# Score tiles, buffers and tail of the last attention layer, rearranged

## The edit

Scores go by halves: for one half m of the channels, both sequences at once, in eight matmuls of 32 rows by 64 columns, into four banks (256 columns of each), with keys masked in four copies and not eight and without the zero-padded queries. The mask is added in two instructions of 512 columns, and one reduction of 1024 columns takes the maxima. Scores are made three halves ahead, where it was three units, and `sc` and `pT` are used with eight buffers. The two output tiles and their sums have two banks as before, in another layout; the transposed stream, the queries and the projected output share bank 7. Of the values' sums, one matmul now takes 128 columns. In ScalarE's slots the evictions of stream and queries come ahead of the exponentials. The output bias is added to the residual by POOL in the MLP stage. Centring and scaling by the deviation move to one ScalarE activation, gamma and beta to POOL, with two more small POOL operations for its bias. The copies of the values become transfers.

```diff
-        k3z = sb("k3z", [P, SLOTS, BT, KVH, S])
+        k3z = sb("k3z", [P, SLOTS, BT, GROUPS, S])
...
-        b_s3 = (bank[2], bank[3])
-        b_o3 = (bank[6], bank[5])
+        moments3_made, rstd3_steps = sems("moments3_made", SLOTS), sems("rstd3_steps", SLOTS)
+        nmax3_made, rsum3_made = sems("nmax3_made", HALVES), sems("rsum3_made", SLOTS)
+        stats3_made, normed3_made, scaled = (sems(n, SLOTS) for n in ("stats3_made", "normed3_made", "scaled"))
+
+        b_s3 = psum[:, 0:QUARTERS, 0:H]
+        b_p3T, b_x3T, b_q3, b_end3 = bank[4], bank[7], bank[7], bank[7]
+        b_o3, b_sum3 = (bank[5][:, 0:H], bank[6][:, 0:H]), (bank[5][:, H:2 * H], bank[6][:, H:2 * H])
+        x3o = hT
...
+                def load_values3(i, u):
+                    if not is_first(i):
+                        sp.wait_ge(o3_made[u], i)
+                    sp.dma_start(v3z[:, u, :, :, :, :], v3[:, bass.ds(BT * (SLOTS * i + u), BT), :, :, :]).then_inc(v3z_in[u], 16)
...
+                def keys3(i, u):
+                    if not is_first(i):
+                        pool.wait_ge(s3_made[KT * u + KT - 1], i)
+                    for b in range(BT):
+                        last = nc.gpsimd.tensor_tensor(k3z[:, u, b, :, :], spread(k3T[:, SLOTS * i + u, b, :], 1, GROUPS),
+                                                       spread(four_mask[:, :], 2, S), ALU.mult)
+                    last.then_inc(k3z_made[u], 1)
...
                 def deviation3(i, u):
                     pool.wait_ge(moments3_made[u], i + 1)
-                    nc.gpsimd.tensor_tensor(rstd3[:, u:u + 1], moments3[:, u, 1:2], l3_eps[:, :], ALU.add).then_inc(with_eps3[u], 1)
-                    pool.wait_ge(with_eps3[u], i + 1)
+                    nc.gpsimd.tensor_tensor(rstd3[:, u:u + 1], moments3[:, u, 1:2], l3_eps[:, :], ALU.add).then_inc(rstd3_steps[u], 1)
+                    pool.wait_ge(rstd3_steps[u], 4 * i + 1)
                     nc.gpsimd.tensor_tensor(rstd3[:, u:u + 1], rstd3[:, u:u + 1], rsqrt_power[:, 0:1], ALU.pow)\
-                        .then_inc(rstd3_made[u], 1)
+                        .then_inc(rstd3_steps[u], 1)
+                    pool.wait_ge(rstd3_steps[u], 4 * i + 2)
+                    nc.gpsimd.tensor_tensor(less_mean[:, u:u + 1], moments3[:, u, 0:1], rstd3[:, u:u + 1], ALU.mult)\
+                        .then_inc(rstd3_steps[u], 1)
+                    pool.wait_ge(rstd3_steps[u], 4 * i + 3)
+                    nc.gpsimd.tensor_tensor(less_mean[:, u:u + 1], zeros[:, :], less_mean[:, u:u + 1], ALU.subtract)\
+                        .then_inc(rstd3_steps[u], 1)
+
+                def deliver3(i, u):
+                    pool.wait_ge(normed3_made[u], i + 1)
+                    if not is_first(i):
+                        pool.wait_ge(stored[u], 16 * i)
+                    nc.gpsimd.tensor_tensor(result[:, u, :], normed3[:, u, :], l3_gamma[:, :], ALU.mult).then_inc(scaled[u], 1)
+                    pool.wait_ge(scaled[u], i + 1)
+                    nc.gpsimd.tensor_tensor(result[:, u, :], result[:, u, :], l3_beta[:, :], ALU.add).then_inc(result_made[u], 1)
 
                 def less_max3(i, k):
-                    pool.wait_ge(nmax3_made[k % UT], reached(i, k))
-                    s = sc[:, k % UT, :, :].rearrange("p h (g n) -> p (h g) n", g=2)
-                    nc.gpsimd.tensor_tensor(s, s, spread(nmax[:, k % UT, :], 2, S), ALU.add).then_inc(s3_less_max[k % UT], 1)
+                    h, p = k // 2, k % 2
+                    pool.wait_ge(nmax3_made[h], i + 1)
+                    s = sc[:, k, :, :].rearrange("p r (g n) -> p (r g) n", g=2)
+                    nc.gpsimd.tensor_tensor(s, s, spread(nmax[:, h, p * KVH:(p + 1) * KVH], 2, S), ALU.add)\
+                        .then_inc(s3_less_max[k % UT], 1)
 
                 def slot3(i, k):
                     after = not is_last(i)
+                    if k + 5 < UNITS:
+                        less_max3(i, k + 5)
+                    elif after:
+                        less_max3(i + 1, k + 5 - UNITS)
+                    if after and k == 0:
+                        keys3(i + 1, 0)
                     if k == 0 and not is_first(i):
-                        values3(i, 1)
-                    if k + AHEAD < UNITS:
-                        less_max3(i, k + AHEAD)
-                    elif after:
-                        less_max3(i + 1, k + AHEAD - UNITS)
-                    if after and k == 1:
-                        keys3(i + 1, 0)
-                    if k == 3 and not is_first(i):
+                        deviation3(i - 1, 0)
+                    if k == 2 and not is_first(i):
+                        deliver3(i - 1, 0)
+                    if after and k == 4:
+                        keys3(i + 1, 1)
+                    if k == 4 and not is_first(i):
                         deviation3(i - 1, 1)
-                    if after and k == 4:
-                        values3(i + 1, 0)
-                    if after and k == 5:
-                        keys3(i + 1, 1)
-                    if k == 7:
-                        deviation3(i, 0)
+                    if k == 6 and not is_first(i):
+                        deliver3(i - 1, 1)
 
...
                 def turn_stream3(i, u):
                     pe.wait_ge(x3_in[u], 16 * (i + 1))
                     if u or not is_first(i):
-                        pe.wait_ge(x3T_kept[1 - u], i + u)
+                        pe.wait_ge(q3_kept[1 - u], i + u)
                     else:
-                        pe.wait_ge(gelu_made[0], TRIPS)
+                        pe.wait_ge(yT_kept[1], TRIPS)
+                    if not is_early(i):
+                        pe.wait_ge(res3_made[u], i - 1)
                     for k in range(KT):
                         last = nc.tensor.transpose(b_x3T[:, k * P:(k + 1) * P], x3_ring[:, u, k * P:(k + 1) * P], ident[:, :])
...
-                def scores3(i, k):
-                    u, b, m = k // UT, k // KT % BT, k % KT
+                def scores3(i, h):
+                    u, m = h // KT, h % KT
                     pe.wait_ge(q3_kept[u], i + 1)
                     pe.wait_ge(k3z_made[u], i + 1)
-                    if k >= 2 or not is_first(i):
-                        pe.wait_ge(s3_kept[(k - 2) % UT], reached(i, k - 2))
+                    if h >= 1 or not is_first(i):
+                        pe.wait_ge(s3_masked[(2 * h - 1) % UT], reached(i, 2 * h - 1))
                     else:
-                        pe.wait_ge(gelu_made[2 + k], TRIPS)
-                    nc.tensor.matmul(b_s3[k % 2][:, :], qz[:, u, m, b, :, :], k3z[:, u, b, :, :], start=True, stop=True)\
-                        .then_inc(s3_made[k % UT], 1)
+                        for j in range(UPS):
+                            pe.wait_ge(gelu_made[j], TRIPS)
+                    for r in range(QUARTERS):
+                        rows = slice(r * GROUPS * L3_D, (r + 1) * GROUPS * L3_D)
+                        for b in range(BT):
+                            last = nc.tensor.matmul(b_s3[b * S:(b + 1) * S, r, :], q2[rows, u, m, b, :], k3z[rows, u, b, :, :],
+                                                    start=True, stop=True)
+                    last.then_inc(s3_made[h], 1)
 
...
-                def values3(i, k):
-                    u, b, m = k // UT, k // KT % BT, k % KT
-                    pe.wait_ge(p3T_kept[k % UT], reached(i, k))
-                    if k % UT == 0:
-                        pe.wait_ge(v3z_made[u], i + 1)
+                def values3(i, h):
+                    u, m = h // KT, h % KT
+                    if m == 0:
+                        pe.wait_ge(v3z_in[u], 16 * (i + 1))
                         if not is_first(i):
                             pe.wait_ge(att3_made[u], i)
                         else:
-                            pe.wait_ge((v2_kept[1], x3_kept[1])[u], TRIPS)
-
-                    for w, col in ((v3z[:, u, b, :, :, :], 0), (None, H)):
-                        for j in range(QUARTERS):
-                            for g in range(2):
-                                row = g * S + j // 2 * 4 * L3_D
-                                at = col + m * P + b * S
-                                o = j % 2
-                                last = nc.tensor.matmul(b_o3[u][row:row + 4 * L3_D, at:at + S],
-                                                        w[:, j // 2, 2 * o:2 * o + 2, :] if w is not None else ones3[:, o, :, :],
-                                                        pT[:, k % UT, j, g * S:(g + 1) * S], start=(o == 0), stop=(o == 1))
-                    if k % UT == UT - 1:
+                            pe.wait_ge((x3_kept[1], v2_kept[1])[u], TRIPS)
+                    for p in range(2):
+                        pe.wait_ge(p3T_kept[(2 * h + p) % UT], reached(i, 2 * h + p))
+
+                    for b in range(BT):
+                        for p in range(2):
+                            for r in range(QUARTERS):
```

(230 more changed lines are left out.)

78 lines of the change are left out of this document (40 added, 38 removed).

## The computation

```python
H, NH, KVH, HD, EPS = 256, 32, 8, 8, 1e-06
q = (x @ Wq + bq).reshape(b, l, KVH, 4, HD).transpose(0, 2, 3, 1, 4)
k = (ctx @ Wk + bk).reshape(b, s, KVH, HD).transpose(0, 2, 1, 3)
v = (ctx @ Wv + bv).reshape(b, s, KVH, HD).transpose(0, 2, 1, 3)
scores = jnp.einsum('bkgld,bksd->bkgls', q, k) * HD ** -0.5 + mask
attn = jax.nn.softmax(scores, axis=-1)
out = jnp.einsum('bkgls,bksd->bkgld', attn, v).transpose(0, 3, 1, 2, 4).reshape(b, l, H)
y = out @ Wo + bo + x
mu, var = mean(y), variance(y)
return (y - mu) * rsqrt(var + EPS) * gamma + beta
```

## Baseline

| what | us |
|---|---|
| time, median of 3 runs | 377.11 |
| profiled execution, its time | 375.59 |
| span of the profiled execution | 373.5 |
| fourth layer, from 274.00 to 372.50 | 98.50 |
| in it: TensorE, VectorE, ScalarE, POOL busy | 81.19, 84.58, 44.30, 52.96 |
| last stretch, 345.39 to 372.50 | 27.11, VectorE busy 21.84, granted clock 0.85 |
| VectorE, one reciprocal of 128x256 (L1744) and one division (L1746) | 1.746, 0.425 |
| VectorE, one residual (L1750), statistics (L1754), aggregation (L1757) | 0.416, 0.427, 0.177 |
| VectorE, one centring (L1761), one beta (L1768) | 0.406, 0.764 |
| POOL, one subtraction of the maxima (L1099) | 1.059 |
| ScalarE, one exponential (L1589), one eviction (L1595) | 0.631, 0.573 |

### Its profile

How to read it: one execution, slowest core, us unless ns; L and a number is a source line. 1 busy time by engine, 2 the same in 40 slices (tenths; PEclk the granted TensorE clock), 3 DMA queues, 4 the chain that set the end, 5 groups by cost and what they waited for, 6 DMA issues and landing times.

```text
span 373.5 us, 9971 instructions
## 1 busy us (share of the span) xinstructions
PE 331.1 (89%) x3856; PEld 259.8 (70%) x3856; DVE 226.5 (61%) x476; ACT 180.1 (48%) x466; POOL 110.8 (30%) x177
## 2 busy tenths in 40 slices
PE   4789996899959999999997899999999989888852
PEld 3578885799947777877875788888856655455531
DVE  5288887445533586766777220000357899999985
ACT  2555654245523766666865423124365653555320
POOL 3010033000012434224442050000255666557420
PEclk9999999999988999999999899999999999999995
DMA  4911179022501110011000000000000001000000
GB/s 133 351 35 60 28 211 212 0 58 57 143 0 43 45 46 32 14 46 43 0 3 2 2 14 16 0 0 14 16 14 18 2 17 43 2 14 14 16 16 28
DMA packets 25841, 16.84 MB, mean 45 GB/s; under 512 B 16080, under 2 KB 24272, under 8 KB 25808
## 3 DMA queue, kind: packets, MB, share of 16 engines
q1 hardware_dynamic: 25808, 16.38, 16.2%
HBM read 9.03 MB, written 1.05 MB: 27 GB/s over the span
## 4 chain that ended last, share of the span: by engine, by line
PE 44%; DVE 16%; issue 5%; ACT 2%; POOL 1%; DVEq 0%; POOLq 0%; ACTq 0%
PE psum L1301 7%; PE psum L1316 7%; PE psum L1188 5%; PE psum L1141 4%; DVE sc L1734 4%; PE psum L1205 4%; DVE rsum L1744 3%; PE psum L1161 3%; PE psum L1179 2%; PE psum L1350 2%; PE psum L1220 2%; DVE res L1752 2%; PE psum L1154 2%; DVE nmax L1738 2%; DVE res L1764 2%
## 5 line engine op out<-in xcount | busy, mean ns | idle before, releaser
L1099 POOL TENSOR_TENSOR sc<-sc,nmax 128x512 f32<-128x512 f32 x32 | 33.9, 1059 | 76.3 <-DVE nmax L1738 76.3
L1589 ACT ACTIVATE sc<-sc 128x512 f32<-128x512 f32 x32 | 20.2, 631 | 43.4 <-POOL sc L1099 43.3
L1360 PEld LDWEIGHTS psum<-ident,sc 128*128 128x128 f32 x128 | 14.0, 140 | 30.4 <-ACT sc L1589 26.4
L1350 PE MATMUL psum<-k3z,qz 128*128 128x512 f32 x64 | 33.4, 609 | 0.5
L1651 DVE TENSOR_REDUCE nmax<-psum 128x8 f32<-128x1024 f32 x16 | 19.6, 1224 | 23.0 <-PE psum L1179 23.0
L1799 DVE TENSOR_TENSOR x_tok<-psum,x_tok 128x256 f32<-128x256 f32 (+1 forms) x8 | 3.4, 424 | 45.7 <-PE psum L1316 45.7
L1565 ACT ACTIVATE gT<-psum,columns 128x256 f32<-128x256 f32 x32 | 13.4, 470 | 33.4 <-PE psum L1301 33.4
L1495 ACT COPY pT<-psum 128x512 f32<-128x512 f32 x32 | 18.7, 585 | 22.2 <-PE psum L1188 22.1
L1301 PE MATMUL psum<-yT,mlp_w 128*128 128x256 f32 (+1 forms) x128 | 28.6, 379 | 0.0
L1316 PE MATMUL psum<-mlp_w,gT 128*128 128x256 f32 x128 | 28.4, 379 | 0.0
L1360 PE MATMUL psum<-ident,sc 128*128 128x128 f32 x128 | 19.8, 277 | 9.4 <-ACT pT L1595 9.4
(11 more groups left out here) (166 smaller groups left out, 755.5 us busy)
## 6 DMA issues: line engine op xcount, KB each, us to landing
mlp_w<-in_mlp_w SPq DMA_DIRECT2D x2, 1024.0 KB, 8.8
ring<-hT SPq DMA_DIRECT2D x8, 256.0 KB, 2.4
squares<-in_squares SPq DMA_DIRECT2D x1, 1536.0 KB, 10.7
x_ring<-in_x SPq DMA_DIRECT2D x8, 128.0 KB, 2.2
c_ring<-in_ctx SPq DMA_DIRECT2D x8, 128.0 KB, 2.4
l_weights<-in_l_weights SPq DMA_DIRECT2D x1, 1024.0 KB, 5.4
c_ring<-hT SPq DMA_DIRECT2D x8, 128.0 KB, 2.3
x_ring<-hT SPq DMA_DIRECT2D x8, 128.0 KB, 2.3
```

The source lines that it names most:

```text
L1099: nc.gpsimd.tensor_tensor(s, s, spread(nmax[:, k % UT, :], 2, S), ALU.add).then_inc(s3_less_max[k % UT], 1)
L1350: nc.tensor.matmul(b_s3[k % 2][:, :], qz[:, u, m, b, :, :], k3z[:, u, b, :, :], start=True, stop=True)\
L1360: last = nc.tensor.transpose(b_p3T[:, h * P:(h + 1) * P], sc[:, k % UT, h, :], ident[:, :])
L1589: nc.scalar.activation(sc[:, k % UT, :, :], sc[:, k % UT, :, :], ACT.Exp).then_inc(p3_made[k % UT], 1)
```

## Timing with the edit

Change in run time: -3.3%.

The changed kernel takes 365.25 us (median of 4 runs, 363.45 to 366.21) where the kernel before takes 377.37 us: a ratio of 0.967, 95% interval 0.965 to 0.970. Its profiled execution took 364.78 us, with a span of 363.0 us.

What follows compares the result with a forecast made beforehand. VectorE was taken to bound the kernel in the fourth layer, TensorE just behind. Five half trips save 7 us, the last trip 6, the longer tail returns about 2: 377.1 - 11, about 366 us, range 357 to 371.

Steps and rivals of the forecast that it cites:

- VectorE bounds the loop before: Fourth layer, kernel before: VectorE busy 23.62 us of a 24.97 us trip, TensorE just behind at 22.29 us.
- VectorE keeps about 17 us of work a trip and TensorE about 16: Fourth layer, changed kernel: work left per trip, about 17 us on VectorE and about 16 us on TensorE.
- A half trip takes 10.9 us, because VectorE waits 1.8 us for the projection and the scores behind it: Fourth layer's loop: VectorE's work plus about 1.8 us idle makes 10.9 us; five half trips save about 7 us.
- Filling takes about as long as before: Start of the fourth layer: filling was expected to take about as long as before, with only a little lost.
- Nothing changes ahead of the layer: Everything ahead of the fourth layer: the forecast's sum had no term for a change there.
- The last trip saves 6 us, and the longer tail gives 2 back: End of the fourth layer: masks mostly already done save 6 us; the last tile's longer tail costs about 2 us.
- The strongest way to the other side, a shared bank that stalls TensorE 3 us in each trip: Fourth layer: bank for stream, queries and output stalls TensorE, trip stays near 25 us, total 379 us; slower had chance 0.05.

## Review

### Why the prediction was right

The forecast was 366 us in a range of 357 to 371 us, and 365.25 us was measured. It had the mechanism of the loop, but it missed two terms and mis-sized two more, and that the errors cancel is luck.

**Main cause.** The gain is two gains, each from one part. Moving the tail (bias, centring, gamma, beta) off VectorE shortens the loop: with that part alone five half trips fell from 60.69 to 53.52 us and the kernel took 371.56 us. The retiled scores, masked three halves ahead, shorten the last stretch: with them it is 21.59 us, and 23.02 us with the tail back on VectorE, against 28.11 us before and 28.31 us with the tail alone moved. In the last stretch VectorE is busy 9.57 us and TensorE 10.01, where with the tail alone moved they are busy 14.56 and 16.94 us, at the same granted clock of 0.78: four masks and four maxima that stood in it are now done before it begins. With scores only two halves ahead it took 27.34 us, at a clock of 0.69, where other kernels with the new tiles took 22.91 us at 0.73 and 23.02 us at 0.66. So the distance matters there; how much cheaper scores add, the runs do not separate. The new tiles do not shorten the loop by themselves: with the tail back on VectorE five half trips took 68.04 us and the kernel 381.49 us, above the 377.67 us of the kernel before beside them.

**VectorE bounds the loop before.** Right. It was busy 56.63 of 60.69 us; relieved of the tail alone, the loop fell by 7.17 us until TensorE was busy 52.71 of 53.52 us.

**VectorE keeps about 17 us of work a trip and TensorE about 16.** Right within 1 us: 40.11 and 40.77 us in two and a half trips, so 16.0 and 16.3.

**A half trip takes 10.9 us, because VectorE waits 1.8 us for the projection and the scores behind it.** The wait is there and the total is right, 10.84 us, but two sizes in it cancel. VectorE's stretches of work were put at 2.75 (twice), 2.3 and 1.3 us and took 2.46, 2.2 and 1.1, so 8.2 us and not 9.1; and it waits 2.6 us and not 1.8, on average 2.1 after the division and 0.5 ahead of the second half, for which the sum had nothing. With the scores put ahead of the projection the wait after the division vanished at four of the five divisions, and the half trip took 9.84 us. With the scores issued twice a half trip took 11.21 us, against 10.62 us at the same granted clock of 1.00, so they lie on the path for part of their time. Against the kernel before, the five half trips saved 6.5 us, where 7 were forecast.

**Filling takes about as long as before.** This step failed. From the MLP's first matmul to the first division 74.52 us became 79.38 us, 4.9 us more. Up to the MLP's last down projection it is 1.0 us less (54.93 against 55.94 us). From there to the first transposition of scores it is 2.9 us more. In the kernel before:

```profile
266.12 3.62 PE L1316 MATMUL psum<-mlp_w,gT 128*128 128x256 f32 x16
...
270.46 0.60 PE L1360 MATMUL psum<-ident,sc 128*128 128x128 f32 x4
```

In the changed kernel:

```profile
262.74 3.72 PE L1344 MATMUL psum<-mlp_w,gT 128*128 128x256 f32 x16
...
270.01 0.66 PE L1391 MATMUL psum<-ident,sc 128*128 128x128 f32 x4 [2.04 <-ACT sc L1625]
```

Two lists hold the transposition up side by side. In POOL's, the bias additions of the MLP stage come ahead of the layer's first subtraction of maxima, so that waits for the last tile of the MLP. In ScalarE's, the eviction of the second tile's queries, and with it the table load (1.28 us), come ahead of the first exponential. Either list alone is enough: the 4.34 us before became 6.51 us with only POOL's list changed (the tail alone moved), and stayed at the changed kernel's 7.27 us without the bias additions on POOL (the tail back on VectorE). With the first exponential put ahead of that eviction it was 6.62 us, and ScalarE then waited for POOL. No run undoes both.

From the first transposition to the first division it is another 2.9 us more (17.18 against 14.24 us). Of that 1.7 us go with the clock: TensorE was granted 0.52, so mostly its lower level of 1.2 GHz, from 271.40 to 278.50 us, and two kernels that kept 1.00 there (the exponential put ahead, the tail put back) took 15.44 and 15.45 us. Why the clock fell is open: TensorE had waited 2.04 us just before, but with the tail back on VectorE it waited as long and kept 1.00. The last 1.2 us no run tests. One candidate is that six halves, so twelve units, are masked by the first division and not eight units: VectorE's busy time in the whole stretch rose from 17.45 to 21.25 us. It is work that the last stretch no longer has.

**Nothing changes ahead of the layer.** The sum had no term for it, and the MLP began 2.37 us earlier. About 0.9 us of that was there at the third layer's start (109.85 against 110.76 us). The rest is the end of the third layer: the kernel before ran at a granted clock of 0.61 from 203.20 to 207.60 us, while the changed kernel had 1.00 from 202.30 to 205.20 us. The code there is the same in both, so this is not a gain of the change: other kernels with that same code began the MLP between 208.38 and 211.95 us.

**The last trip saves 6 us, and the longer tail gives 2 back.** The first half is right, and the term of the tail was mis-sized. The last stretch fell by 6.52 us in all. Up to the start of the last projection it fell by 6.4 us. From the end of that projection to the end of the span the new tail does cost more, 6.82 against 6.03 us, but that is 0.8 us and not 2. The last projection itself took 1.15 us where it had taken 2.09, which gives that back; this goes with the granted clock, 1.00 from 352.76 to 356.20 us after and 0.65 from 363.13 to 367.50 us before. The chain of waits at the end of the kernel before (start, length, what):

```profile
365.38 2.09 PE psum L1392 x4
367.49 0.44 DVE res L1750
...
370.90 0.42 DVE result L1768
```

The same chain at the end of the changed kernel:

```profile
355.03 1.15 PE psum L1428 x4
356.20 0.43 DVE res L1815
...
359.45 0.64 POOL result L1118
```

**The strongest way to the other side, a shared bank that stalls TensorE 3 us in each trip.** It did not come: over the whole layer TensorE's projection waited once, 1.5 us, for the queries to leave that bank.

The terms as measured are -2.4 (ahead of the MLP), +4.9 (MLP and filling), -6.5 (five half trips) and -6.5 (last stretch); as forecast they were 0, about 0, -7 and -4. The total agreed better than its terms.

### What to carry to other kernels

Where one engine is nearly always busy, ask what stops the loop once it is relieved: here taking work off VectorE alone ran into TensorE (52.71 of 53.52 us busy), and the cheaper scores did not shorten that loop (54.22 us) until they stood ahead of the projection (49.20 us). Then look in an in-order list for what stands ahead of the instruction that the other engine waits for: scores put ahead of the projection gave 4.5 us more (360.80 us) without a changed instruction. Count the filling and the emptying of a pipeline as terms of their own, and look at the lists of the engines ahead of its first instruction: work moved to an idle engine (the bias on POOL) can stand in front of the stage's first step. Where two lists delay the same step side by side, taking one away gives little.

### What the runs showed of the hardware

How far ahead scores are made mattered more than anything else that was varied: two halves and not three took 40 us more (404.99 against 365.25 us), with every engine's busy time in its five half trips of 82.16 us at 67% or less (TensorE 54.83, VectorE 40.20 us). The granted clock there was 0.75 and not 0.97, so part of the loss is slower matmuls: TensorE's busy time in five half trips rose from 40.77 to 54.83 us for the same work.

The granted clock is not a matter of the kernel alone. The same changed kernel was granted 0.959 to 0.973 in its four executions and took 366.21 to 363.45 us, and after the same wait of 2.04 us at the same transposition one kernel fell to 0.52 and another kept 1.00. A swap that seems to give 2.9 us gave about 1 us where the clocks agreed.

The same VectorE addition of 128x256 with two sources in SBUF takes 1.04 us beside POOL's work and 0.42 us where POOL is idle, as the kernel before shows. Its timeline in the loop:

```profile
291.31 2.10 POOL L1099 TENSOR_TENSOR sc<-sc,nmax 128x512 f32<-128x512 f32 x2
...
292.65 1.04 DVE L1752 TENSOR_TENSOR res<-res,rows_in 128x256 f32<-128x256 f32 x1
```

Its chain of waits at the end, with POOL idle:

```profile
362.11 0.44 DVE res L1752
362.57 0.43 DVE stats L1754
```

So the tail was dear on VectorE in the loop partly because it ran beside POOL. The Trainium skill (SBUF — State Buffer, Who interferes with whom) has the shared port pair of VectorE and POOL as an exclusive lock. These rows agree, while the residual, which reads one source from PSUM, took 0.41 us at 292.20 beside the same POOL work.
